# Own loads for the first head's high parts, own semaphores for two rows, more identity products, another order list

**Profile.** The page is one execution under the profiler, slowest core; times in us unless marked ns, Lnnn a source line. Parts: engine busy times, 40 slices in busy tenths (PEclk is TensorE's granted clock), DMA queues, the critical chain, the costliest instruction groups (busy, mean ns, idle before and its releaser), DMA issues.

```text
span 407.3 us, 8910 instructions; the slowest of 8 cores (404.6 to 407.3 us)
## 1 busy us (share of the span) xinstructions
PE 390.5 (96%) x3119; PEld 143.4 (35%) x3119; DVE 349.8 (86%) x785; ACT 353.6 (87%) x413; POOL 221.2 (54%) x298
## 2 busy tenths in 40 slices
PE   7779999999999999999999999999999999999996
PEld 6434633223232323232433332323323234322352
DVE  4989899699999999999888799999899996988633
ACT  2889477689999999999988999999999996988861
POOL 8862633579795449578322149344569722277220
PEclk9899999899999999999999999999999999999999
DMA  6914364032033222232433113323214142200003
GB/s 185 288 47 91 63 138 64 23 58 67 15 87 88 66 61 54 50 75 60 89 75 84 28 29 93 63 62 94 45 19 100 27 102 41 82 1 19 2 1 105
DMA packets 24375, 27.91 MB, mean 69 GB/s; under 512 B 6166, under 2 KB 17050, under 8 KB 24330
## 3 DMA queue, kind: packets, MB, share of 16 engines
q1 hardware_dynamic: 24330, 27.34, 28.2%
HBM read 18.72 MB, written 1.20 MB: 49 GB/s over the span
## 4 chain that ended last, share of the span: by engine, by line
PE 69%; ACT 12%; DVE 6%; issue 6%; DMA 4%; SPq 1%; POOL 1%; ACTq 0%
PE ps L727 25%; PE ps L664 14%; PE ps L685 12%; ACT exps L937 8%; PE ps L641 2%; PE ps L615 2%; PE ps L816 2%; PE ps L796 2%; PE ps L695 2%; DMA x_in<-in_x 2%; DMA b_col<-in_b 2%; PE ps L797 2%; PE ps L739 1%; ACT early L989 1%; DVE peaks L1169 1%
## 5 line engine op out<-in xcount | busy, mean ns | idle before, releaser
L937 ACT ACTIVATE exps<-ps 128x1024 f32<-128x1024 f32 x256 | 248.5, 1031 | 13.1 <-PE ps L685 9.9
L1169 DVE TENSOR_REDUCE peaks<-ps 128x1 f32<-128x512 f32 x368 | 234.1, 684 | 23.0 <-PE ps L664 20.7
L727 PE MATMUL ps<-exps,v_ones 128*32 128x512 f32 x1024 | 135.8, 605 | 0.0
L664 PE MATMUL ps<-k_stack,q_stack 48*128 48x512 f16 x472 | 117.6, 383 | 0.5 <-DMA q_stack<-q_part 0.3
L685 PE MATMUL ps<-q_stack,k_stack 50*128 50x512 f16 x512 | 108.0, 384 | 2.1 <-ACT xt_high L947 0.8
L664 PEld LDWEIGHTS ps<-k_stack,q_stack 48*128 48x128 f16 x472 | 33.0, 94 | 86.2 <-DVE peaks L1169 54.2
L1424 POOL TENSOR_SCALAR peak_rest<-peak 128x4 f32<-128x4 f32 x32 | 7.1, 220 | 83.1 <-DVE peak L1174 65.2
L685 PEld LDWEIGHTS ps<-q_stack,k_stack 50*128 50x128 f16 x512 | 25.6, 93 | 62.6 <-ACT exps L937 48.2
L1157 DVE CUSTOM_DVE_ANT_0 ps<-ps,bias_max 128x512 f32<-128x512 f32 x64 | 43.0, 712 | 2.9 <-PE ps L664 2.6
L727 PEld LDWEIGHTS ps<-exps,v_ones 128*32 128x32 f32 x1024 | 20.7, 108 | 40.7 <-issue 39.7
L1310 POOL TENSOR_TENSOR early<-early,zero_col 128x512 f16<-128x512 f32 x16 | 16.6, 1038 | 24.7 <-DVE x_in L1194 16.1
(11 more groups left out here) (179 smaller groups left out, 505.0 us busy)
## 6 DMA issues: line engine op xcount, KB each, us to landing
bias_max<-bias_dram SPq DMA_DIRECT2D x32, 320.0 KB, 3.7
bias_exp<-bias_dram SPq DMA_DIRECT2D x32, 80.0 KB, 2.8
x_in<-in_x SPq DMA_DIRECT2D x4, 512.0 KB, 7.6
q_stack<-q_part SPq DMA_DIRECT2D x30, 64.0 KB, 2.3
k_stack<-k_part SPq DMA_DIRECT2D x30, 64.0 KB, 2.3
k_stack<-k_part SPq DMA_DIRECT2D x34, 32.0 KB, 2.1
q_stack<-q_part SPq DMA_DIRECT2D x34, 32.0 KB, 2.0
hid_parts<-in_w2t SPq DMA_DIRECT2D x1, 1024.0 KB, 13.5
```

What stands on the lines that cost most here:

```text
L664: pe.matmul(ps[:, max_slot(place), :], q_stack[rows, n % SLOTS, queries], k_stack[rows, n % SLOTS, pair * CHUNK:(pair + 1) * CHUNK], start ...
L727: last = pe.matmul(ps[g * VCOLS:(g + 1) * VCOLS, ATT_BANK, :], v_ones[:, key_tile, n, :], exps[:, tile % RING, :], start=quad == 0, stop=q ...
L937: act.activation(exps[:, at:at + len(tiles), :], ps[:, bank:bank + len(tiles), :], ACT.Exp, scale=scale_of_exps).then_inc(ring_taken, 1)
L1169: dve.tensor_reduce(into, src, AX.X, ALU.max).then_inc(unit_done, 1)
```

**Old kernel.**

- median of 3 runs: 407.78 us (407.44 to 408.37)
- profiled execution, its own time: 409.13 us
- its span, slowest core (cores 5 and 7): 407.3 us
- spans of cores 0 to 7: 404.7, 407.0, 404.6, 405.3, 405.9, 407.3, 404.7, 407.3 us
- busy: TensorE, VectorE, ScalarE, GpSimd: 390.5, 349.8, 353.6, 221.2 us
- chain that ended last: PE 69%, ACT 12%, DVE 6%, issue 6%, DMA 4%
- core 7, TensorE busy in 24 to 32, 32 to 40, 40 to 50 us: 5.59, 8.00, 9.97 us
- core 7 and core 5, TensorE busy in 60 to 80 us: 18.28 and 19.68 us

**Computes.**

```python
xn = layernorm(x)
q, k, v = heads(xn @ Wq + bq), heads(xn @ Wk + bk), heads(xn @ Wv + bv)
energy = einsum('bhqd,bhkd->bhqk', q, k) + bias_table[clip(rel, 0, 498)]
att = softmax(energy / (sqrt(256) * clip(temperature, 0.1, 10)))
attn = (att @ v, heads joined) @ Wp + bp
ffn = gelu(xn @ bw1.T + b1) @ bw2.T + b2      # bw = mean(|w|) * sign(w)
out = x + attn + ffn
```

**Change tried.** The load of each piece of the first head is parted in two steps: `L` brings the 16 high rows and waits for `high_ok`, `q` brings the 32 rows of both parts and waits for `part_ok`. The second half of the first query piece now counts toward `first_loaded[1]` and not `first_loaded[0]`. The value bias and the projection weight have semaphores of their own. The number of identity products ahead of each turn of x in the first two chunks goes from 1 to 1, 1, 1, 2 and 5, 2, 3, 3. The list is another one; its head is shown, and the rest differs in the same manner.

```diff
@@ -83,8 +83,9 @@
 EARLY = [("k", 0), ("q", 0), ("k", 2), ("k", 1), ("k", 3), ("q", 1)]
 FIRST_OF = (0, 0, 1, 2, 3, 4)
 WARMING, WARMING_AFTER = 8, 13
-WARM_TURN = 1
+WARM_TURN = {(0, 0): 1, (0, 1): 1, (0, 2): 1, (0, 3): 2, (1, 0): 5, (1, 1): 2, (1, 2): 3, (1, 3): 3}
 FIRST_LOADS = [2 * sum(1 + (EARLY[i][0] == "q") for i in range(len(EARLY)) if FIRST_OF[i] == f) for f in range(5)]
+FIRST_LOADS[0], FIRST_LOADS[1] = FIRST_LOADS[0] - 2, FIRST_LOADS[1] + 2
 
 LATE = [("k", c) for c in range(CHUNKS)] + [("q", c) for c in range(QCHUNKS)]
 PREP = len(EARLY) + 2 * CHUNKS
@@ -94,20 +95,20 @@
 
 
 ORDER = """
-MB0r81W2M7nnnUrtGotnWnttt3Mnipujnrwtt4ijnte5GpieWijnwnneEzje6fZtnMttEptifeeiFjrEjFKWqfeFqentntntqnwE
-tvfFiijjsmmmeemmE%feemmEfqFvQFvmmsm%vqvmmvmqmmvvmmkR&mv#vmmvgvTmmRvvmmmvvgmmmXl%lmRmA%mmXlmmlmXmPkm#
-XmmAmXmXmPTmXRR%mXmmlmmllmkmlmXmPmRXmmAXmmAmXmcXmP%XmamllXmmPTmXm#mlmlm&mmkXPmmXmXdPTXmXmmPmaXdmHmkN
...
+M0Bur8o12WGnn73nnUMt4tprWwpMztntntinjniwrtWtjt5neGiji6enjnetnptEtteeMrfiWFijjEefnnneEtFLfneqLtwtqtEi
+ivfKLjLFjmFmmeeeZEfmqmmeEfvqv%mmFms%LqLvvmFmqvmmvmmvgvmmmvkvsmmv#mmv%QgTvmmmvvmmmRXllmRmAmmXlm%ml&kX
+mRmPmmXmARmmXlmmlRXmmPTXmm%mk#XmlRlmXmPTmXmmAXmmAXmmXPcmaXmllmXmmPmmX%mkldlmmNXmPNmmXmX&PTmXmmXPmmaX
@@ -169,7 +170,8 @@
     "E": [("take_early", i) for i in range(len(EARLY))],
     "f": [("part_of", i) for i in range(len(EARLY))],
     "F": [("low_early", i) for i in range(len(EARLY))],
-    "q": [("load_first", i) for i in range(len(EARLY))],
+    "q": [("load_first", i, 1) for i in range(len(EARLY))],
+    "L": [("load_first", i, 0) for i in range(len(EARLY))],
     "z": [("scale_bias",)],
     "Z": [("split_bias",)],
     "o": [("ones_beside_v",)],
@@ -356,6 +358,7 @@
         wv_loaded, bv_wide_ok = sem("wv_loaded"), sem("bv_wide_ok")
         w_loaded = [sem(f"w_loaded{w}") for w in range(2)]
         rows_loaded = sem("rows_loaded")
+        bv_loaded, wproj_loaded = sem("bv_loaded"), sem("wproj_loaded")
         w1_loaded, w2_loaded = sem("w1_loaded"), sem("w2_loaded")
         ident_ok, consts_ok, v_ones_ok = sem("ident_ok"), sem("consts_ok"), sem("v_ones_ok")
         pool_step, dve_step = sem("pool_step"), sem("dve_step")
@@ -393,7 +396,7 @@
         x_rows = x.rearrange("(t p) c -> p t c", p=P)
         out_rows = out.rearrange("(t p) c -> p t c", p=P)
         STACK_LOADS = 8
-        SMALL_LOADS, ROW_LOADS = 4, 5
+        SMALL_LOADS, ROW_LOADS = 4, 3
 
         block = ctx.enter_context(nc.Block())
 
@@ -417,16 +420,25 @@
                 sp.dma_start(dst[at:at + 2 * HDIM, :], parts).then_inc(signal, 16)
                 sp.dma_start(dst[at + 2 * HDIM:at + 3 * HDIM, :], parts[:, high, :]).then_inc(signal, 16)
 
-            def load_first(i):
+            def load_first(i, part):
 
                 what, c = EARLY[i]
-                sp.wait_ge(consts_ok, CONSTS)
-                sp.wait_ge(part_ok, i + 1)
                 tokens = slice(c * CHUNK, (c + 1) * CHUNK)
+                if part == 0:
+                    sp.wait_ge(consts_ok, CONSTS)
+                    sp.wait_ge(high_ok, i + 1)
+                else:
+                    sp.wait_ge(part_ok, i + 1)
                 for half in range(2) if what == "q" else (c // QCHUNKS,):
                     cols = slice((c % QCHUNKS) * CHUNK, (c % QCHUNKS + 1) * CHUNK)
-                    dst, part = (q_stack[:, 0, cols], q_part) if what == "q" else (k_stack[:, 0, cols], k_part)
-                    load_rows(dst, HALF * half, part[0:HDIM, 0, :, tokens], HIGH_AT[what], first_loaded[FIRST_OF[i]])
+                    dst, parts = (q_stack[:, 0, cols], q_part) if what == "q" else (k_stack[:, 0, cols], k_part)
+                    signal = first_loaded[1 if (what, c, half) == ("q", 0, 1) else FIRST_OF[i]]
+                    at = HALF * half
+                    if part == 0:
+                        sp.dma_start(dst[at + 2 * HDIM:at + 3 * HDIM, :],
+                                     parts[0:HDIM, 0, HIGH_AT[what], tokens]).then_inc(signal, 16)
+                    else:
+                        sp.dma_start(dst[at:at + 2 * HDIM, :], parts[0:HDIM, 0, :, tokens]).then_inc(signal, 16)
 
             load_x(CHUNK_ORDER[0])
             sp.dma_start(tab_in, tab).then_inc(small_loaded, 16)
@@ -517,11 +529,11 @@
                 sp.wait_ge(part_ok, len(EARLY))
                 if piece == 0:
                     sp.dma_start(bv_col[:, :], bv.rearrange("(k p) -> p k", p=P),
-                                 allow_slow_non_contiguous=True).then_inc(rows_loaded, 16)
+                                 allow_slow_non_contiguous=True).then_inc(bv_loaded, 16)
                 elif piece == 1:
                     sp.dma_start(b2_row[:, :], row_on_all(b2)).then_inc(rows_loaded, 16)
                 elif piece == 2:
-                    sp.dma_start(wproj[:], weight(wp)).then_inc(rows_loaded, 16)
+                    sp.dma_start(wproj[:], weight(wp)).then_inc(wproj_loaded, 16)
                 elif piece == 3:
                     sp.dma_start(bp_row, row_on_all(bp)).then_inc(rows_loaded, 16)
                 elif piece == 4:
@@ -576,7 +588,7 @@
                     pe.wait_ge(factors_ok, 1)
                 if i >= 2 and t == 0:
                     pe.wait_ge(xt_low_ok, KT * i)
-                for _ in range(WARM_TURN if i < 2 else 0):
+                for _ in range(WARM_TURN.get((i, t), 0)):
                     pe.matmul(ps[:, X_BANKS[i], t * P:(t + 1) * P], ident[:, :], ident[:, :], start=True, stop=True)
                 pe.wait_ge(xn_ok, TPC * i + t + 1)
                 for k in range(KT):
@@ -765,7 +777,7 @@
                         last = pe.matmul(ps[:, bank, m:m + 1], w1_raw[:, 0, m * P:(m + 1) * P],
                                          all_ones[:, 0:1], start=True, stop=True)
                 else:
-                    pe.wait_ge(rows_loaded, 16 * ROW_LOADS)
+                    pe.wait_ge(wproj_loaded, 16)
                     pe.wait_ge(bv_wide_ok, 1)
                     for k in range(KT):
                         last = pe.matmul(ps[:, bank, 0:EMB], bv_wide[:, k, :], wproj[:, k, :], start=k == 0,
@@ -1470,7 +1482,7 @@
 
             def widen_bv():
 
-                pool.wait_ge(rows_loaded, 16 * ROW_LOADS)
+                pool.wait_ge(bv_loaded, 16)
                 for k in range(KT):
                     ins = pool.tensor_scalar(bv_wide[:, k, :], all_ones[:, :], bv_col[:, k:k + 1], None, ALU.mult)
                 ins.then_inc(bv_wide_ok, 1)
```

More of the change, by code:

```diff
@@ new lines @@
+mRmPmmXmARmmXlmmlRXmmPTXmm%mk#XmlRlmXmPTmXmmAXmmAXmmXPcmaXmllmXmmPmmX%mkldlmmNXmPNmmXmX&PTmXmmXPmmaX
+mHmmd%Hm#%mmPmXmmXSNmXmPXkmmNmhXPThXmXmmPmaXmXmPXmd&NkNmmHHmX#mmPmmXmPmhmN%NXPT%NaXmmmXPdmXmNmXmXmmX
+hPkXmmmXPVTXmmDSXmmXmP&maVXmXdmPmhhXmmXPmXmmXP#kmDVmmXPTXhmmXmXmmHammkHmmDmhP&mmPmXmXmP%TdSDhmXmmPam
+XXmdmPmhm%XmkVXPXmmmXPXmhXmmhhPamXXmmPhTXmXNkmmmHHmhmPhm%mXmXmPmhm#dXSNXmmXPkTamDmXmhPN%TmXmmhXPmmXm
+NdDPNXmmN&#mXPmmah%XXdNmPhkmXmmXmhmXm%XmXSmhmXmXPXmmmXPTDmNXmmPmamDNXmPNXmkm&mXdPXmmX#PTVXmmmhXPmkXm
@@ new lines @@
+%ayymmXdmXmmXPXmmmXPDmmXPTVDmm%mXPmk&aXmXmPXmmSyyXmmm#XPXmmXPXmmmX%PdTaXmmXmmyyDmmmXkPdXmmXPTXmmmXPX
+mmVXmP%mXmHHmmmHSaHmmPXkmmyyhmXmmDPXmmmhX&PdXmmX#m%PTkamXdmDmPTDhmmXmmXPXhhmmmXhPXmm%XmPhkVmamXVXmPX
+mmmHhHS#mmP&XhmmXdTPmkhmmXPaXmmDOXmmmXmXmXmmX%PTXmhmhmXPhXm%m&XmPXdkmDmmPahmXmHmmHSmXmPmmVXmPm#mXPdT
+XkmmmXPmaXXmmPhTX%mmX%mmdDPXmmXPXmmmXPkSaXmXmPXmmmdhXPXmmX&P%TXmmmDPmaXmXmPmX#mmhdXkSXmhmXPTXmmmXPXm
+mDm%&PbmkaDhdXmmPmmXhmhXPmmXmXhPmmXPaTXmmXPmXmmkdXP#mmXXmmPTXmXm%mPhmaXmXhSOXmmPX%kmmXP&TmXmmyyXmmmX
@@ L111 @@
+PmmX#ydymmXyymXmmXPmmak%XXmmPXmmmXPXmmXd&PTmXmmXPmXmmayySXmmXkPXmmmXPdXmmP%TXmXmPammXXbmmPdmXmXPmmXm
+PkXXmmPTSaXmXmP&XmmPmXmXPmdmXPamXXmmPmXmmdkXSXPTPPaOJXdXJSJXXJOXXJJXXPPPPadJJ
 """
```

**After the run.** New time over old: 1.005, so close to no change.

The changed kernel takes 410.66 us (median of 20 runs), the kernel before, in 20 runs beside it, 408.66 us; the ratio is 1.005, with a 95% interval of 1.0036 to 1.0064. So the change makes the kernel slower by half a per cent. A few executions, here and in the experiments, fell into a slower state in which a die runs at a lower clock; the ratios and the shares and medians of core spans leave them out, the median times in us hold them.

The account below looks back on a forecast made before the run. The prediction took the kernel near the change as bound first by a chain through DVE, GpSimd and the first head's loads, then by TensorE. Its sum was 407.8 - 1.0 - 0.3 = 406.5 us, range 405.0 to 408.1.

Parts of the forecast that it names:

- The first maximum would start 1.7 us earlier, of which 1.0 us reaches the end: First head's load: high rows leave before the split is done, first maximum at about 29.05 us; 1.0 us gain taken.
- The own semaphores end the hole behind b_col, worth 0.3 us at the slowest core: Value bias: its widening waits for all five row loads; own semaphores remove 1.5 us of TensorE idle, 0.3 us counted.
- The identity products fit into idle time: Turns of x in the first chunks: added products stand before waits, so most fit into idle time; zero counted.
- The new list brings other work forward: Order list: with maxima feeding DVE earlier, it supports the 1.0 us taken for the first load; no size of its own.
- the first term: First load: the first maximum starts 1.7 us earlier, of which 1.0 us is taken as gain.
- The way to slower that the prediction named: Second chunk's first turn: four more products (0.8 us) delay x; row loads, first exponentials worse placed; 409.0 us, slower 0.15.

**Why the prediction was wrong.**

The prediction was 406.5 us, faster by 1.3 us; measured was a ratio of 1.005, two microseconds slower.

**The main cause is the new order list.** With all of the new code under the old list the kernel took 0.9958 of the time before, with the new list 1.005. So the code gains 0.4% and the list loses 0.9%. Two places of the list make most of this loss, 0.4% and 0.4 to 0.6%, too near each other to rank; with both put right the ratio is 0.9973.

*A load with too short a lead.* The bias for the maxima of head 8, second half, is issued 2.9 to 4.5 us ahead of its use in place of 6.9 to 7.1 us, and it took 3.6 to 7.1 us to land. On six of eight cores VectorE waited 0.6 to 2.7 us for it and TensorE went idle behind it, and on the three with 2.4 us and more TensorE's granted clock then fell to 0.50. With this one load moved forward in the list, and nothing else, the ratio fell from 1.005 to 1.0009. It makes the slowest core slower, not the fastest (404.6 us with it, 404.5 without).

*The first 271 steps.* With these steps of the new list in front of the old list, and the new code, the ratio is 1.0016 in place of 0.9958, and every core is later: the fastest core of a run takes 405.4 in place of 403.2 us. The first peak rows, the finished maxima that the exponentials need, are ready 2.4 us later: TensorE is idle for 0.8 us more behind the first maximum, waiting for VectorE's part of x, and the list puts more other work there; the first exponentials start 1.1 us later. VectorE's cast of the first query piece, which the new list puts behind two other steps, starts 1.8 us later (median), but the first maximum does not (25.5 us from the first statistics in both).

**Step by step.**
- *The first maximum would start 1.7 us earlier, of which 1.0 us reaches the end.* With the early loads alone, put into the kernel before, it took 407.78 us, ratio 0.9956, which is 1.8 us. The direction was right; that the size is near is partly luck, for the path was another. The first maximum moved 0.3 us (median) and not 1.7, since TensorE was busy until then, as the prediction saw. The gain shows 15 us later: the queue reached the first peak rows earlier and the first exponentials started 0.8 us earlier. In the whole change none of it was left; the first exponentials start 1.0 us later than before.
- *The own semaphores end the hole behind b_col, worth 0.3 us at the slowest core.* The hole is gone in the profiled executions: TensorE is busy 20.00 of 20 us from 60 to 80 us on every core, and 19.68 us on every core with the new code under the old list, where core 7 of the kernel before had 18.28. What this is worth stays open. The ratio is 0.9958 with semaphores and identity products beside the early loads and 0.9956 with the loads alone, and 0.3 us, or 0.07%, is below what these ratios can tell. Core 5 of the kernel before, which ended as late without this hole, had a fall of the clock of its own at 265 us.
- *The identity products fit into idle time.* The same pair of ratios shows no cost above some 1 us. One thing was misread: the two rows of 0.39 us are one product. The five products ahead of the second chunk's first turn took 1.28 us, 0.9 us more than the one of before, which is near the 0.8 us that the prediction named, and TensorE still waited 0.82 us behind them.
- *The new list brings other work forward.* This is the step that failed. It was counted as a help to the first term and at no cost, without following any load of it to its use. The runs show a loss of 0.9%, or 3.8 us, between the old and the new list under the same code. The way to slower that the prediction named did say that row loads and the first exponentials might come into worse places. The first exponentials did; the bias load at 206 us, which cost 0.4%, was not named.

The last projections, of which the new list puts two behind the last product with v and the old one only one, moved time without costing it on the core that was read. The chain's end on core 6, before and after (start, duration, what):

```profile
397.81 1.08 PE ps L816 x4
```

```profile
396.40 1.94 PE ps L828 x8
```

The product with v ends 1.4 us earlier, the projection behind it takes 0.9 us longer, and the spans are 404.7 and 404.5 us.

**What to carry to other kernels.**

When a static order is changed, follow each transfer from its issue to its first use, and set this lead against the slowest landing seen of that kind, not the median: leads of 2.9 to 4.5 us against landings of 3.6 to 7.1 us cost 3.3 to 3.7 us on the three worst cores of an execution, although two cores never waited. The Trainium skill, "DMA: Bandwidth & Descriptors", section "Rules for kernel authors", says to issue a transfer early and to wait on its semaphore late; these traces agree, with a wait for the same load on six cores at leads of 2.9 to 4.5 us and on none at leads over 12. Test a new order apart from new code: here the code was worth 0.4% and the order lost 0.9%, and only the sum was seen. And look at the spans of all cores over all runs, not only at the slowest: a loss that moves the fastest core too (403.2 to 405.4 us with the new first steps) has another kind of cause than one that moves only some cores.

**What the runs showed of the hardware.**

The landing of transfers of one kind and size varied between cores and moments: a 320 KB load of the bias took 3.1 us at best and, in the same execution of the kernel before, 8.6 us at worst, from issue to landing.

A hole can cost more than its length. On core 2 of the changed kernel TensorE was idle 1.42 and 0.61 us in two windows (2.00 less 0.58 and 1.39), and then ran at a granted clock of 0.50 and 0.69 for two more. The three cores with such a hole (waits of 1.7 to 2.0 us in all) took 357.0 to 357.4 us from the first exponentials to the end, the three that waited 0.3 us or less 353.7 us: 3.3 to 3.7 us more for a hole of 2 us or less. In seven of the eight kernels that were profiled, the slowest core (or one of two that tie) is one whose clock fell somewhere behind 30 us, at 52, 72, 73, 121, 215, 263, 265 or 266 us. The Trainium skill, "TensorE: Matmul & The Clock Gate", section "What's actually happening", names two states, 1.2 and 2.4 GHz, and lets activity decide between them; the row at 0.50 agrees. The busy time of one 2 us row does not foretell a fall. With the late load moved forward, core 3 had this at 118 us (columns as above: length, busy of PE, PEld, DVE, ACT, POOL, granted clock, DMA share, GB/s):

```profile
118.00:120.00 2.00, 1.51 (x24) 0.80 (x23) 1.55 (x4) 1.57 (x2) 0.00 (x0) 1.00 0.01 2
...
122.00:124.00 2.00, 2.00 (x10) 0.43 (x7) 0.86 (x2) 0.96 (x3) 0.46 (x1) 0.50 0.29 73
```

TensorE was busy 1.51 of 2 us and the clock fell to 0.50, and this core ended at 407.6 us, the last of the eight. Core 0 of the kernel before was busy 1.41 of 2 us at 262 us and kept its full clock (1.00 in the window behind it too):

```profile
262.00:264.00 2.00, 1.41 (x18) 0.59 (x18) 1.84 (x5) 2.00 (x3) 1.92 (x2) 1.00 0.52 136
```
